# Query magnitudes and bias sums of a second attention layer, taken during the first layer's last five tiles

**Profile.** The page is one execution under the profiler, slowest core; times in us unless marked ns, Lnnn a source line. Parts: engine busy times, 40 slices in busy tenths (PEclk is TensorE's granted clock), DMA queues, the critical chain, the costliest instruction groups (busy, mean ns, idle before and its releaser), DMA issues.

```text
span 932.1 us, 12065 instructions
## 1 busy us (share of the span) xinstructions
PE 908.1 (97%) x4164; PEld 478.3 (51%) x4164; DVE 592.0 (64%) x987; ACT 386.5 (41%) x1012; POOL 373.6 (40%) x399
## 2 busy tenths in 40 slices
PE   7999989999999999998999999999999999999998
PEld 5888623444445788833444444444444444444443
DVE  4988696877775888868788886667542343232112
ACT  1384385565454176367455555544212111111111
POOL 0086224445541039213446774256545425341111
PEclk9999999999999999999999999999999999999999
DMA  9845251345877625312344486710010101001001
GB/s 325 321 169 171 69 135 34 69 80 113 170 176 218 215 98 176 89 24 29 62 79 96 87 190 165 232 23 12 12 57 12 23 34 32 15 12 46 1 1 45
DMA packets 147521, 91.34 MB, mean 98 GB/s; under 512 B 120450, under 2 KB 121090, under 8 KB 146436
## 3 DMA queue, kind: packets, MB, share of 16 engines
q1 hardware_dynamic: 146740, 89.94, 36.1%
q10 hardware_dynamic: 720, 0.62, 0.2%
HBM read 56.99 MB, written 4.19 MB: 66 GB/s over the span
## 4 chain that ended last, share of the span: by engine, by line
PE 88%; DVE 6%; DMA 2%; POOL 1%; issue 1%; ACT 1%; SPq 0%; ACTq 0%; DVEq 0%; POOLq 0%
PE pair L1089 17%; PE kvp L1124 17%; PE pair L1139 17%; PE acc L1109 16%; PE kvp L1032 12%; PE pair L1052 5%; DVE vreg L805 2%; DMA ls<-ctxT_dram 1%; PE acc L1044 1%; PE kvp L1070 1%; PE pair L1070 1%; PE acc L1070 1%; DVE tot L826 1%; DVE mreg L758 1%; DVE qk_bias L979 0%
## 5 line engine op out<-in xcount | busy, mean ns | idle before, releaser
L979 DVE SCALAR_TENSOR_TENSOR qk_bias<-qk_bias,up 128x512 f16<-128x512 f32 x64 | 73.9, 1155 | 194.3 <-POOL qk_bias L541 194.3
L1139 PE MATMUL pair<-mreg,qk_bias 128*128 128x512 f16 x768 | 176.1, 379 | 2.5 <-DVE qk_bias L979 2.4
L1089 PE MATMUL pair<-mreg,hT 128*128 128x512 f16 x768 | 170.6, 379 | 1.1 <-issue 1.1
L684 ACT ACTIVATE qk_bias<-kvp,vec,dn_f 128x512 f32<-128x512 f32 x64 | 49.8, 778 | 209.5 <-PE kvp L1124 209.2
L1124 PE MATMUL kvp<-mreg,vreg 128*128 128x512 f16 x576 | 132.1, 379 | 0.0
L620 ACT ACTIVATE ls<-ls,ntop 128x64 f32<-128x64 f32 x512 | 125.2, 333 | 0.0
L1139 PEld LDWEIGHTS pair<-mreg,qk_bias 128*128 128x128 f16 x768 | 74.9, 98 | 93.7 <-DVE qk_bias L979 3.8
L1089 PEld LDWEIGHTS pair<-mreg,hT 128*128 128x128 f16 x768 | 75.0, 98 | 92.7 <-issue 2.7
L1109 PE MATMUL acc<-vreg,pt_hi 128*128 128x512 f16 x512 | 115.7, 379 | 0.5 <-DMA pt_hi<-ph 0.5
L541 POOL TENSOR_SCALAR qk_bias<-qk_bias,up 128x512 f16<-128x512 f32 x64 | 45.6, 713 | 166.5 <-ACT qk_bias L684 166.2
L1124 PEld LDWEIGHTS kvp<-mreg,vreg 128*128 128x128 f16 x576 | 56.4, 98 | 68.0
(11 more groups left out here) (103 smaller groups left out, 1188.4 us busy)
## 6 DMA issues: line engine op xcount, KB each, us to landing
vreg<-weights_dram SPq DMA_DIRECT2D x48, 512.0 KB, 6.1
ls<-w_dram SPq DMA_DIRECT2D x32, 256.0 KB, 3.4
mreg<-weights_dram SPq DMA_DIRECT2D x15, 512.0 KB, 5.4
x<-x_dram SPq DMA_DIRECT2D x4, 1024.0 KB, 5.6
vreg<-w_dram SPq DMA_DIRECT2D x4, 1024.0 KB, 5.4
mreg<-w_dram SPq DMA_DIRECT2D x4, 1024.0 KB, 7.0
y_dram<-x SPq DMA_DIRECT2D x16, 256.0 KB, 2.1
ls<-ctxT_dram ACTq DMA_DIRECT2D x4, 128.0 KB, 5.8
```

Of the source, the lines that this page charges most:

```text
L684: a.activation(g32[:, f % 2], kvp[f % 2][:], ACT.Gelu, scale=dn_f[:, 0:1], bias=vec[:, o:o + 1]).then_inc(s_gelu, 1)
L979: v.scalar_tensor_tensor(gh[:, slot, 1], g32[:, slot], up[:, UP_G:UP_G + 1], gh[:, slot, 0], ALU.mult, ALU.subtract).then_inc(s_g, 1)
L1089: last = t_.matmul(pairs[slot][:, grp * BLK:(grp + 1) * BLK], hT[:, slot, half * C + c, :], m16[:, grp * GH:(grp + 1) * GH, b, c, mhalf, : ...
L1139: last = t_.matmul(pairs[q // 2][:, (q % 2) * BLK:(q % 2 + 1) * BLK], gh[:, f % 2, half, q * P:(q + 1) * P], w[:, whalf], start=(f == 0 an ...
```

**Old kernel.**

| what | value |
|---|---|
| median of 3 runs | 936.87 us (934.9 to 937.26) |
| the profiled execution: its time, its span | 933.96 us, 932.1 us |
| busy share: PE, DVE, ACT, POOL | 97%, 64%, 41%, 40% |
| chain that ended last: PE, DVE, DMA, POOL | 88%, 6%, 2%, 1% |
| PE idle before the query products (L1052), both layers, ended by DVE | 2.3 us |
| granted TensorE clock over the span | 1.000 |

**Task.**

```python
def _cross_attention(q_in, kv_in, wq, bq, wk, bk, wv, bv, wo, bo, bias_k, bias_v):
    qh = (q_in @ wq + bq).reshape(b, q_len, H, K)
    kh = (kv_in @ wk + bk).reshape(b, t, H, K)
    vh = (kv_in @ wv + bv).reshape(b, t, H, K)
    kh = jnp.concatenate([kh, jnp.broadcast_to(bias_k, (b, 1, H, K))], axis=1)
    vh = jnp.concatenate([vh, jnp.broadcast_to(bias_v, (b, 1, H, K))], axis=1)
    logits = jnp.einsum('bqhk,bthk->bhqt', qh, kh) / scale
    weights = jax.nn.softmax(logits, axis=-1)
    ctx = jnp.einsum('bhqt,bthk->bqhk', weights, vh).reshape(b, q_len, H * K)
    return ctx @ wo + bo

def _forward(x, xf_1, xf_2, ...):
    h = _layer_norm(x, ln1_scale, ln1_offset)
    x = x + _cross_attention(h, xf_1, wq1, ...)
    h = _layer_norm(x, ln2_scale, ln2_offset)
    x = x + _cross_attention(h, xf_2, wq2, ...)
    h = _layer_norm(x, ln_mlp_scale, ln_mlp_offset)
    return x + gelu(h @ w_fc1 + b_fc1) @ w_fc2 + b_fc2
```

**Modification.** After the sums of each of the first layer's tiles 11 to 15, VectorE takes the magnitude and the two bias sums of one pair of the second layer's query weights; the remaining three pairs follow at the second layer's start, with pairs 1 to 3 of its keys. The second layer's bias sums write their unused products to other parts of `qk_bias`, which belong to batches 0 and 1, since batches 2 and 3 are still read; so ScalarE's first write of the second layer's key bias (head 0, not head 8) waits for all bias sums.

```diff
+WQ_EARLY = 5
...
             def m_head(l, h):
                 n = H * l + h
                 act.wait_ge(s_qkbmm, n + 1)
-                if h == GH:
+                if h == (0 if l else GH):
                     act.wait_ge(s_bq, H * (l + 1))
...
+            def junk(l, h):
+                if l == 0:
+                    return qk_bias[:, 1 + h % (B - 1), GH * S:]
+                return (qk_bias[:, 0, 0:GH * S], qk_bias[:, 1, 0:GH * S], qk_bias[:, 1, GH * S:])[h % (B - 1)]
+
+            def wq_part(l, j):
+                wq_mag(l, j)
+                offset_bias(l, 2 * j)
+                offset_bias(l, 2 * j + 1)
+
             def offset_bias(l, h):
...
-                v.tensor_tensor_reduce(qk_bias[:, 1 + h % (B - 1), GH * S:], wqv_at(h), orow, 1.0, vec[:, o:o + 1], ALU.mult, ALU.add,
+                v.tensor_tensor_reduce(junk(l, h), wqv_at(h), orow, 1.0, vec[:, o:o + 1], ALU.mult, ALU.add,
                                        bq[:, h:h + 1]).then_inc(s_bq, 1)
...
-                    wq_mag(l, j)
-                    offset_bias(l, 2 * j)
-                    offset_bias(l, 2 * j + 1)
+                    if l == 0:
+                        wq_part(l, j)
+                    elif 1 <= j <= J - WQ_EARLY:
+                        wq_part(l, WQ_EARLY + j - 1)
                     k_mag(l, j)
...
                     tile_sums(base + i)
+                    if not last_layer and i >= T - WQ_EARLY:
+                        wq_part(l + 1, i - (T - WQ_EARLY))
```

**Outcome.** Slower: a run takes 0.59% more time than it did.

The kernel became slower: 940.71 us (median of 7 runs, 940.2 to 944.21) against 935.35 us before (7 runs, 934.28 to 937.26), a ratio of 1.0059 with a 95% interval of 1.0042 to 1.0076, or some 5.5 us. The forecast was 5.4 us more than the 936.87 us measured before.

What follows compares the result with a forecast made beforehand. The prediction took TensorE to bound the kernel, its products back to back through the first layer's last tiles. It summed 936.87 + 5.6 (TensorE's wait) − 0.2 (the context's load) = 942.3 us, between 938.4 and 944.6.

Steps and rivals of the forecast that it cites:

- The insertion's length and GpSimd: Behind the sums of tiles 11 to 15: each insertion takes 3.29 us, its first bias sum 1.54 us, held by GpSimd's normalisation.
- The fall-back per tile: In VectorE's loop: each tile falls back 3.29 − 1.43 = 1.86 us, and tile 14, behind three insertions, 5.6 us.
- No slack at tile 14: Transpose of tile 14's probabilities, issued at 287.88, takes about 4.2 us, wanted at 292.09; so TensorE waits some 5.6 us.
- The context's load: Queued behind the transposes, it lands within TensorE's wait at tile 14 and saves its 0.2 us.
- What was moved away gave nothing back: VectorE's removed work beside the second layer's key products was under TensorE's unbroken work, so it gives nothing back.

**Why the forecast of a loss held, and which of its sizes did not.**

**The main cause.** Five insertions of 3.21 us, one magnitude and two bias sums each behind the sums of tiles 11 to 15, stood in a loop of VectorE, ScalarE and VectorE that had 1.43 us to spare per tile. Each made the next tile about 1.77 us later, tile 14 was 5.3 us late (its transpose was issued at 292.94 us, not 287.88 us, while PE ran 0.25 us earlier), and TensorE, which had done all work ahead of it, waited 4.04 us. With the first three insertions alone, behind tiles 11 to 13, the kernel took 941.0 us, as much as the whole change (940.71 us), and with only those behind tiles 14 and 15 it took 935.83 us (ratio 1.0009, interval 0.9999 to 1.0019). So the loss is made by the insertions ahead of tile 14's probabilities, and not by the amount of moved work.

**The insertion's length and GpSimd.** The prediction took 3.29 us for an insertion, from the one that already stood behind tile 15's sums, and said that the first bias sum is held by GpSimd's normalisation. That held: 3.21 us, with 1.53 us for the first bias sum. The sum ends about 0.54 us after the normalisation does: in tile 11 it ends at 254.76 + 1.53 = 256.29, the normalisation at 253.85 + 1.90 = 255.75. With maxima over one tensor in place of the bias sums, an insertion took 2.26 us and the kernel 936.69 us (ratio 1.0012); the first bias sum, moved behind the end of the normalisation by these maxima, took 0.74 us. The Trainium skill's page SBUF — State Buffer, section Who interferes with whom, says that a VectorE instruction with two SBUF inputs contends with a GpSimd instruction that reads SBUF; the trace agrees, with 1.53 us against 0.74 us for the same sum. Of the 0.95 us by which the two insertions differ, 0.8 us is this hold. With maxima the insertion is 0.83 us over the room of 1.43 us and not 1.78 us, and TensorE waits 1.15 us and not 4.04 us. So the hold makes most of the loss by these lengths; a kernel with the same bias sums moved but not held was not run.

**The fall-back per tile.** Forecast 1.86 us a tile; measured, summed up from tile to tile, 1.78, 3.55, 5.32 and 6.77 us at the maxima of tiles 12 to 15 (they start at 256.82, 267.18, 277.54 and 287.90 us before, at 258.34, 270.47, 282.60 and 294.41 us after, with 0.26 us added since tile 11 was that much earlier). Tile 15 lost less, 1.45 us, since VectorE's wait there was 1.75 us. With magnitudes alone an insertion took about 1.07 us and fitted into the room: 935.06 us, ratio 1.0004.

**No slack at tile 14: this step missed.** The prediction gave the transpose 4.2 us, the median of five, and so found no slack and a wait of 5.6 us. The transpose landed in 3.05 us. The trace before had this already: its DMA issues from 286 to 295 us, in which tile 14's transpose stands alone, show

```profile
pt_hi<-ph SPq DMA_TRANSPOSE x1, 3.1
```

so that one, issued at 287.88 us, was there at 291.0 us, 1.1 us before TensorE wanted it. After the change TensorE came to it at 291.84 us, 0.25 us earlier than before, where an undelayed transpose, issued at 287.62 us, would have landed at 290.7 us: some 1.2 us of slack, and the wait was 4.04 us.

**A term that was missing.** After this wait TensorE's granted clock was 0.50 for three microseconds, and 16 products took 5.11 us instead of 3.62 us: 1.49 us that the prediction did not have. After the wait of 1.15 us, in the kernel with maxima, the clock stayed at 1.00. So the terms are 4.04 + 1.49 − 0.21 (the wait for the context, which vanished) = 5.32 us, against 5.31 us between the two traces from tile 13's second product to the second layer's keys. That the forecast loss of 5.4 us met the measured one (935.35 to 940.71 us) so closely is luck: a wait that was too long by 1.5 us stood in for a clock that was left out.

**The context's load: right in size, wrong in its way.** The prediction let the load of the context, queued behind the transposes, land within TensorE's wait. It was issued only at 298.29 us, behind tile 14's second transpose (297.01 us), and landed in 3.8 us at 302.1 us, long after the wait had ended at 296.04 us. The wait for it vanished because the slow products kept TensorE busy until 302.70 us. An estimate from these rows: at full clock TensorE would have come to tile 14's second half at 299.5 us and waited 0.5 us for its transpose (3.0 us from issue to landing), then come to the keys at 301.8 us and waited 0.3 us for the context. So of the 1.49 us some 0.6 us came on top, and the rest covered waits that would have stood there instead; no run shows this.

**What was moved away gave nothing back.** The prediction said that VectorE's work beside the second layer's key products lay under TensorE's unbroken work. With magnitudes alone moved and no tile late, TensorE's wait in the second layer's query products was 1.06 us after 1.05 us, and the time that of before (935.06 us against 935.04 us).

**What to carry to other kernels.**

Idle time of an engine in a tile is not room for more work where the engine stands in a loop with others: the room is the one wait in that loop which is not caused by the loop itself (here 1.43 us for TensorE, while VectorE was idle 1.43 + 0.55 + 0.39 = 2.37 us a tile), and what exceeds it adds up from tile to tile until the consumer is caught. Cost an inserted operation at the place where it will run, with what the other engines do there: here GpSimd starts a pass of 1.90 us behind the sums of each tile, and a two-input operation beside it took twice its time (1.53 us, not 0.74 us). Where the consumer catches up first, at the end of a phase, look at which buffer is issued last, count only the insertions ahead of it, price the one transfer that counts by its own row (3.1 us) and not by a median (4.2 us), and add what the clock costs after a long wait (1.49 us here).

**What the runs showed of the hardware that was not expected.**

- After a wait of 4.04 us TensorE ran at half its clock for about 3 us (16 products 5.11 us, and 6.50 us in the kernel with three insertions after a wait of 4.18 us), after one of 1.15 us it did not (3.63 us). After the wait of 2.35 us at the MLP the clock fell in three of the six profiled executions, those in which TensorE had also waited at tile 14, and stayed at 1.00 in the other three; why it fell there stays open.
- Transposes of one size by DMA landed in 4.0 to 6.0 us for tiles 10 to 13, where the last weight load of 512 KB had been issued 0.6 to 1.5 us ahead of them, and in 3.0 to 3.2 us for tile 14, where it had been issued 4.0 to 5.8 us ahead, in all six kernels. That the loads are the cause was not tested.
